# Common routing in batches during attention, rows scattered into expert order, the second set's ranks and list made between the common tiles

## The edit

Routing of the common set moves into the attention pipeline, in ten batches of 8, 4 or 2 images. A batch's softmax, winners, ranks and places are done in the steps after its last image. Each image's packed rows (normed rows, scale, row number, residual row; 452 numbers for 194) are read back and scattered into `sorted_rows` in expert order by two indirect transfers an image. Buffers of two tensors go from eight to six and five. `common` is a new function with a fixed count of 53 tiles: it loads its rows as contiguous blocks, adds the residual row in its last operation, and writes the output rows by plain indirect transfers. Bisection rounds 4 to 25, the ranks of the second set and its table run between the common tiles, and its list is written by GpSimd in four transfers a tile. In both sets the high and low parts of 192 inputs are packed as 128 + 64 + 64 rows, and layer 2 is three products of 192 columns. `unique` is the former `experts` with that packing.

```diff
-REGION = (NROW + TS - 1) // TS * TS
+REGION = (NROW + TS - 1) // TS * TS + TS
...
+DEEP = 5
+EARLY = 4
+LATE = (BISECT - EARLY + 1) // 2
+FOLD_AT = LATE + 10
+PLACE_FROM = FOLD_AT + 2
+PLACES = 4
...
+NCOL = 256
+META = NCOL
+HCOL = slice(NCOL + 4, NCOL + 4 + C)
+ROW = NCOL + 4 + C
...
+BATCHES = [(8 * b, 8) for b in range(7)] + [(56, 4), (60, 2), (62, 2)]
+GROUPS = 2 * max(c for _, c in BATCHES)
+STAGES = 3
...
-        expert_in = nc.dram_tensor("expert_in", [NROW, SROW], F32, kind="Internal").ap()
+        expert_in = nc.dram_tensor("expert_in", [NROW, ROW], F32, kind="Internal").ap()
+        sorted_rows = nc.dram_tensor("sorted_rows", [LIST, ROW], F32, kind="Internal").ap()
         w_parts = nc.dram_tensor("w_parts", [ALL_E * QE, 128, 2 * WC], F32, kind="Internal").ap()
-        lists = [nc.dram_tensor(f"lists{i}", [LIST, 1], U32, kind="Internal").ap() for i in range(SETS)]
-        logits = sb("logits", [T, NT, ALL_E])
...
-        scale_tiles = sb("scale_tiles", [T, NT, SETS])
-        tables = sb("tables", [1, SETS * COLUMNS], I32)
-        place_id = [sb(f"place_id{i}", [128, 2 * TABLE, 2], U32) for i in range(SETS)]
-        route(nc, sb, sem, psum, logits, lower, valid, lists, expert_in, scale_tiles, tables, place_id)
-        for n in range(SETS):
-            experts(nc, sb, sem, psum, n, identity, tables, lists, place_id, expert_in, w_parts, b1, b2, out)
+                  turns, tri, ident, w_experts, lower, valid, identity, expert_in, sorted_rows, w_parts, plan)
+        common(nc, sb, sem, psum, identity, plan, sorted_rows, unique_list, w_parts, b1, b2, out)
+        unique(nc, sb, sem, psum, identity, plan["tables"][:, COLUMNS:2 * COLUMNS], unique_list, expert_in, w_parts,
+               b1, b2, out)
...
+        turn_of = []
+        for j in range(IMAGES):
+            before = turn_of[j - 1] if j else 0
+            earliest = sum(BATCHES[batch_of(j)]) - 1 + LAST + 4
+            turn_of.append(max(earliest, before + (1 if before < IMAGES else j % 2)))
...
-                    sp.dma_start(rows[at.n:at.n + 1, :, :, 0:C].rearrange("b p t c -> (b p) t c"), n2[at.u % 2][:])\
+                    sp.dma_start(rows[at.n:at.n + 1].rearrange("b p t c -> (b p) t c"), packed[at.u % 2][:])\
                         .then_inc(rows_stored[at.u % 2], 16)
-                    rows = out.rearrange("(b t p) c -> b p t c", b=IMAGES, t=2)
-                    sp.dma_start(rows[at.n:at.n + 1].rearrange("b p t c -> (b p) t c"), h1[at.u % 2][:])\
-                        .then_inc(rows_stored[at.u % 2], 16)
...
+                def load_stage(j):
+                    b = batch_of(j)
+                    sp.wait_ge(meta_stored[b % 2], 16 * (b // 2 + 1))
+                    if j >= STAGES:
+                        sp.wait_ge(sorted_in[j % STAGES], 32 * (j // STAGES))
+                    sp.dma_start(stage[j % STAGES][:], expert_in.rearrange("(b t p) c -> b p t c", b=IMAGES, t=2)[j:j + 1]
+                                 .rearrange("b p t c -> (b p) t c")).then_inc(staged[j % STAGES], 16)
...
+                    for t in range(2):
+                        ins = act.activation(packed[at.u % 2][:, t, C:NCOL], h1[at.u % 2][:, t, C - (NCOL - C):C], ACT.Identity,
+                                             bias=shift[2][:, t:t + 1], scale=rstd[2][:, t:t + 1])
+                    ins.then_inc(n2_done, 1)
...
+                def batch_logits(b):
+                    if b is None:
+                        return
+                    n = tiles_of(b)[1]
+                    x_ = lg[b % 2]
+                    dve.wait_ge(o_read, uses_until(sum(BATCHES[b]) - 1 + LAST, O_USES["LG"] % SLOTS, O_USES))
+                    link(dve.tensor_reduce(each(top, n), by_set(x_, n), AX.X, ALU.max))
...
+                def batch_softmax(b):
+                    if b is None:
+                        return
+                    n = tiles_of(b)[1]
+                    dve.wait_ge(exp_out, b + 1)
+                    link(dve.tensor_reduce(each(total, n), by_set(prob, n), AX.X, ALU.add))
+                    link(dve.reciprocal(each(total, n), each(total, n)))
+                    link(dve.tensor_tensor(by_set(prob, n), by_set(prob, n), over(total, n), ALU.mult))
+                    link(dve.tensor_reduce(each(pmax, n), by_set(prob, n), AX.X, ALU.max))
+                    link(dve.reciprocal(each(total, n), each(pmax, n)))
+                    if b >= 2:
+                        dve.wait_ge(meta_stored[b % 2], 16 * (b // 2))
+                    dve.tensor_tensor(meta[b % 2][:, 0:n, 0:SETS], pmax[:, 0:n, :], total[:, 0:n, :], ALU.mult)\
...
+                def batch_argmax(b):
+                    if b is None:
+                        return
+                    g, n = tiles_of(b)
+                    link(dve.tensor_tensor(by_set(wgt, n), by_set(prob, n), over(pmax, n), ALU.is_equal))
+                    link(dve.tensor_tensor(by_set(wgt, n), by_set(wgt, n),
+                                           order[:].unsqueeze(1).to_broadcast([T, SETS * n, EXPERTS]), ALU.mult))
...
+                def batch_places(b):
+                    if b is None:
+                        return
+                    g, n = tiles_of(b)
+                    m = n * EXPERTS
...
+                    batch_logits(ending(s.n - LAST))
+                    batch_argmax(ending(s.n - LAST - 1))
+                    batch_places(ending(s.n - LAST - 2))
...
+                batch_softmax(last)
+                batch_argmax(last)
+                batch_places(last)
+                dve.tensor_copy(plan["number"][:], carry[:])
+                link(dve.tensor_tensor(plan["work"][0][:, 0:EXPERTS], carry[0:1, :], plan["base"][0:1, :], ALU.add))
+                dve.tensor_copy(plan["ends"][:], plan["work"][0][:, 0:EXPERTS]).then_inc(ends_ready, 1)
+                table_head(dve, link, plan, 0)
+                table_rows(dve, link, plan, 0)
+                table_flags(dve, link, plan, 0)
...
+                def sort_rows(j):
+                    b = batch_of(j)
+                    pool.wait_ge(staged[j % STAGES], 16 * (j // STAGES + 1))
+                    pool.wait_ge(pos_ready, b + 1)
+                    for t in range(2):
+                        g = 2 * j + t
+                        pool.indirect_dma_start(sorted_rows,
+                                                bass.IndirectOffsetOnAxis(ap=plan["pos_c"][:, g:g + 1], axis=0),
+                                                stage[j % STAGES][:, t, :], None, bounds_check=LIST - 1,
+                                                oob_is_err=False).then_inc(sorted_in[j % STAGES], 16)
...
-                for t in range(SCATTERS):
-                    pool.indirect_dma_start(lists[0],
-                                            bass.IndirectOffsetOnAxis(ap=place_id[0][:, t, 0:1], axis=0),
-                                            place_id[0][:, t, 1:2], None, bounds_check=LIST - 1, oob_is_err=False)\
-                        .then_inc(scattered, 16)
...
+                def load_rows(n):
+                    if n is None:
+                        return
+                    landed(sp, out_done, n - DEEP, 32)
+                    row = sp.value_load(table[0:1, n:n + 1], min_val=0, max_val=NULL_AT)
+                    sp.dma_start(rows[n % DEEP][:], sorted_rows[bass.ds(row, TS)].rearrange("(p n) c -> p n c", n=2))\
+                        .then_inc(rows_in[n % DEEP], 16)
...
+                def body(k):
+                    load_rows(tile(k))
+                    if k == 2:
+                        sp.wait_ge(empty_set, 2)
+                        sp.dma_start(unique_list.rearrange("(p n) o -> p (n o)", p=128), empty[:]).then_inc(list_set, 16)
+                        fold_rows(0, ids[:])
+                    if k == FOLD_AT:
+                        sp.wait_ge(pos_ready, 1)
...
+                def scatter(n):
+                    if n is None:
+                        return
+                    pool.wait_ge(ydone, n + 1)
+                    for i in range(2):
+                        pool.indirect_dma_start(out, bass.IndirectOffsetOnAxis(ap=idx_out[n % 2][:, i:i + 1], axis=0),
+                                                y[n % 2][:, i, :], None, bounds_check=NROW - 1, oob_is_err=False)\
+                            .then_inc(out_done[n % 2], 16)
...
+                def place_rows(t):
+                    if t == 0:
+                        pool.wait_ge(list_set, 16)
+                        for i in range(2):
+                            pool.wait_ge(folded_in[i], 16)
+                    pool.indirect_dma_start(unique_list, bass.IndirectOffsetOnAxis(ap=fold[1][:, t:t + 1], axis=0),
+                                            fold[0][:, t:t + 1], None, bounds_check=LIST - 1, oob_is_err=False)\
+                        .then_inc(placed, 16)
+                def body(k):
+                    scatter(tile(k - 4))
```

(136 more changed lines are left out.)

828 lines of the change are left out of this document (530 added, 298 removed).

## The computation

```python
capacity = int(CAP_FACTOR * N / EC)              # N = 64 * 197 = 12608 tokens, EC = 4
pc = softmax(h @ Wsc + bsc)
pmax_c, route_c = max(pc), argmax(pc)
dropped = _drop_mask(route_c, pmax_c, capacity)  # rank by pmax within an expert >= capacity
scale_c = (pmax_c / stop_gradient(pmax_c))[:, None]
common = _expert_mix(h, route_c, W1c, b1c, W2c, b2c, EC) * scale_c
pu = softmax(h @ Wsu + bsu)
pmax_u, route_u = max(pu), argmax(pu)
unique = _expert_mix(h, route_u, W1u, b1u, W2u, b2u, EU) * scale_u
out = common + dropped[:, None] * unique         # each expert: gelu(x @ W1 + b1) @ W2 + b2, 192 -> 768 -> 192
h = h + out                                      # the expert input is layernorm(h)
```

## Where the time went without the edit

| | |
|---|---|
| time, median of 3 runs | 2217.48 us (2216.54 to 2222.51) |
| profiled execution: time, span | 2222.03 us, 2220.3 us |
| mean granted clock of TensorE | 0.912 |
| busy share of the span: TensorE, weight loads, VectorE, ScalarE, GpSimd | 81%, 73%, 69%, 44%, 63% |

### Profiler output for the unedited kernel

One profiled execution on the slowest core, in us unless ns is written; L12 is line 12 of the kernel. 1 busy time (PEld: TensorE's weight loads), 2 busy tenths in 40 slices (PEclk: granted clock), 3 DMA queues, 4 the chain that ended last, 5 costly groups with the idle time before them and its releaser, 6 DMA issues. The chain is left out here.

```text
span 2220.3 us, 57137 instructions
## 1 busy us (share of the span) xinstructions
PE 1804.9 (81%) x18297; PEld 1621.6 (73%) x18297; DVE 1542.0 (69%) x3641; ACT 981.5 (44%) x1927; POOL 1401.7 (63%) x1727
## 2 busy tenths in 40 slices
PE   2799999999999999999998700059887987996996
PEld 2688888888888888888887500049887987886896
DVE  3578888888888888888886277626555664664665
ACT  2256666666666666666665300013232332232332
POOL 3456666666666666666664127747777777774464
PEclk9899999999999999999999555569999999898998
DMA  2455655565556555665563040043233453423642
GB/s 82 118 137 171 170 169 172 172 171 168 168 169 171 169 172 169 172 173 166 173 174 103 24 14 0 2 108 42 37 42 74 88 127 76 82 32 73 151 78 56
DMA packets 192525, 256.31 MB, mean 115 GB/s; under 512 B 72179, under 2 KB 151674, under 8 KB 192328
## 3 DMA queue, kind: packets, MB, share of 16 engines
q1 hardware_dynamic: 143048, 194.76, 32.2%
q0 software_dynamic: 34048, 24.54, 7.6%
q10 hardware_dynamic: 15232, 34.45, 5.5%
HBM read 314.85 MB, written 96.15 MB: 185 GB/s over the span
## 5 line engine op out<-in xcount | busy, mean ns | idle before, releaser
L939 DVE TENSOR_REDUCE s_row_max<-psum 100x4 f32<-100x800 f32 (+2 forms) x320 | 283.5, 902 | 65.7 <-PE psum L547 60.3
L774 ACT ACTIVATE s_p_k<-psum 100x800 f32<-100x800 f32 (+2 forms) x320 | 240.9, 778 | 132.1 <-PE psum L575 132.0
L1599 PE MATMUL psum<-s_e_w,s_e_act_hi 128*128 128x384 f32 x864 | 280.2, 389 | 21.9 <-DVE s_e_act_lo L1699 20.8
L1659 ACT ACTIVATE s_e_act<-psum,s_e_b 128x256 f32<-128x256 f32 x444 | 182.9, 471 | 236.0 <-PE psum L160 212.0
L1055 POOL TENSOR_SCALAR_AFFINE_SELECT s_p_k<-s_p_k 100x400 f32<-100x400 f32 (+2 forms) x320 | 193.1, 613 | 125.1 <-ACT s_p_k L774 124.9
L1020 POOL TENSOR_TENSOR s_rstd<-s_var_eps,s_minus_half 100x2 f32<-100x2 f32 x192 | 133.0, 693 | 203.1 <-DVE s_var_eps L884 203.1
L1520 POOL DMA_INDIRECT out_rows<-s_e_y,s_e_idx_out x140 | 226.7, 1620 | 49.6 <-issue 43.3
L158 PE MATMUL psum<-s_e_xt_hi,s_e_w 96*128 96x256 f32 x888 | 252.7, 285 | 0.0
L159 PE MATMUL psum<-s_e_xt_lo,s_e_w 96*128 96x256 f32 x888 | 249.8, 281 | 0.0
L160 PE MATMUL psum<-s_e_xt_hi,s_e_w 96*128 96x256 f32 x888 | 249.8, 281 | 0.0
L1648 ACT CAST s_e_xt_hi<-psum 96x512 fp32r<-96x512 f32 x76 | 44.3, 582 | 455.2 <-issue 255.9
(11 more groups left out here) (202 smaller groups left out, 5352.2 us busy)
## 6 DMA issues: line engine op xcount, KB each, us to landing
s_e_w<-w_parts ACTq DMA_DIRECT2D x152, 1152.0 KB
s_x_in<-in_x SPq DMA_DIRECT2D x64, 600.0 KB, 5.6
s_q_stack<-qk_dram SPq DMA_DIRECT2D x384, 75.0 KB, 2.6
s_k_stack<-qk_dram SPq DMA_DIRECT2D x384, 75.0 KB, 2.7
w_parts<-s_w_part SPq DMA_DIRECT2D x56, 384.0 KB
qk_dram<-s_qkt_hi SPq DMA_DIRECT2D x64, 300.0 KB, 2.7
qk_dram<-s_qkt_lo SPq DMA_DIRECT2D x64, 300.0 KB, 3.1
s_w_raw<-in_w_experts SPq DMA_DIRECT2D x56, 192.0 KB, 5.5
```

Of the source, the lines that this page charges most:

```text
L774: ins = act.activation(dst.rearrange("p (s a) q -> p a s q", a=2), t_banks[:, :, at0:at0 + (b - a) * n].rearrange("p a (s q) -> p a s q", ...
L939: ins = dve.tensor_reduce(rmax[at.u % 2][:, t, 0:HEADS].rearrange("p (a s) -> p a s", a=2)[:, :, a:b], s_banks[:, :, at0:at0 + (b - a) * n ...
L1599: pe.matmul(l2_bank[p][n], act_p[0][p][:, f, s], w2b[p][:, q, :, at:at + C], start=(f == 0), stop=False, skip_group_check=True)
L1659: ins = act.activation(act_f[tile.p][:, f, :], l1_bank[k][:, i, :], ACT.Gelu, bias=b1b[tile.p][:, f:f + 1])
```

## Measured

Run time went up by 2.8%.

The changed kernel takes 2286.31 us (median of 4 runs, 2270.47 to 2292.51) beside 2219.99 us for the kernel before (4 runs, 2216.54 to 2223.13): a ratio of 1.0283, 95% interval 1.0253 to 1.0314. It is slower; 2095 us was forecast. The profiled execution has a span of 2286.9 us and a mean granted clock of 0.9.

The account below looks back on a forecast made before the run. TensorE was taken to bound attention, with a gap of about 190 us before the experts. Terms -105 - 30 - 8 + 35 + 10 were put at about -100 to -130, giving 2095 us, 8 in 10 between 2040 and 2150.

Parts of the forecast that it names:

- -105: Gap between attention and experts: TensorE's gap of about 190 us shrinks to about 85 us, giving back 105 us.
- -30: Common set: 484 us against about 515, from 42 tiles at 8 us, 11 at 12.5 and 10 us of late rank work.
- -8: Second set of expert tiles: wins about 8 us.
- +35: Attention: charge for batch arithmetic on VectorE (some 7 us in each of ten batches), two scatters an image and heavier row traffic.
- +10: Between the two sets of expert tiles: a barrier costs 10 us.
- 3 us in a step of 17: Attention, GpSimd: two indirect scatters an image take 3 us in a step of 17; part of the 35 us charge.
- The way to "slower": Attention: scatters and in-order waits stretch each of 64 steps by over 2.5 us, giving some 2230 us; slower had chance 0.04.
- Two rounds between common tiles: Common set: 11 of 53 tiles hold two bisection rounds of 3.2 us each and take 12.5 us, VectorE's pace there.
- Tiles at 8 us: Common set: 42 of 53 tiles take 8 us, as gathers and list placing leave and layer 1 has 30 matmuls for 36.

## Afterwards

### Why the prediction was wrong

The forecast was 2095 us, faster by some 125 us; the kernel was slower by 66 us. **Attention is where it failed.** The stretch from the first to the last logits grew from 1122.1 to 1267.4 us, by 145 us, where 35 us had been charged. That alone eats the 108 us that the shorter hole between attention and experts gives. The main cause is the batch arithmetic on VectorE, which TensorE waits for and after which its clock falls, and beside it the row scatters on GpSimd. With the arithmetic left out attention was 74 us shorter, and with the scatters moved behind it 62.5 us shorter.

The forecast's terms, -105, -30, -8, +35 and +10, add up to -98 us, which is 2120; the 2095 took off 25 us more for which there was no term. Measured by the same stretches the terms came to -108, -4, +14, +145 and +20: attention is 110 us of the miss, and the two sets with the way between them are 59 us.

- **The hole: right in the difference.** It was to give 105 us, from 190 to 85, since the routing is done in batches and most rows are scattered before. From the last logits to the first tile's result there were 214.5 us, now 106.4: 108 us gained, from levels that were both some 20 us higher than stated. Attention paid for it.
- **"The slack is small, so I charge 35 us": the step that failed.** It was a guess where a sum was due. The work on VectorE was right: 7.4 us in a batch of eight, 8.6 with no scatters beside it, against the 7 put down. But its price is not its busy time less the engine's idle share. VectorE was idle for some 3 us of each 18.2 us step, yet no batch found any of it: in three steps of the trace before, its idle time is in pieces of 0.8 us at most, each at a wait for another engine, and everything behind the inserted work moves. With the scatters taken out of attention, three steps with a batch still took about 66.3 us for 54.6, 11.7 us for 8.6 us of work.
- **The clock was not in the sum.** In the kernel before, TensorE ran at a granted clock of 1.00 from 500 to 1065 us of attention. In a batch's steps it waits for VectorE for 2.7 to 3.3 us at a time, and in or shortly behind these waits the clock falls to its lower level. Over three such steps it is 0.88 on average, and the same 640 matmuls keep TensorE busy for 59.0 us and not 52.3. Of the 70 us that the arithmetic adds for the same 12,290 matmuls 39 are more busy time, at a clock of 0.95 for 0.99, and 31 idle time.
- **Position was taken for capacity on GpSimd.** "3 us in a step of 17" was counted against GpSimd's idle share. The two scatters stood ahead of the step's first root, for which ScalarE waits, and made each regular step 19.15 us for 18.2. In waits that GpSimd had anyway they cost much less: that edit alone took attention down by 33 us and the kernel to 2255.62 us. With no arithmetic beside them the scatters cost 72 us in all: some 44 at 0.95 us in each of 46 regular steps, 14 in the last six steps, where the pipeline drains, and 14 in single longer steps, whose cause was not separated.
- **The way to "slower" was named and priced too low.** The forecast said that the kernel ends slower if scatters and waits stretch each step by over 2.5 us, to some 2230 us. Attention grew by 145 us over 64 images, 2.3 us a step, and since the two sets gave back nothing, that was enough. A chance of 0.04 was far too low: what the trace had shown was a TensorE that is 95% busy in attention, idle for 28 of 565 us.
- **Two rounds between common tiles: mis-sized, and the overlap was none.** A tile with two bisection rounds was put at 12.5 us, VectorE's busy time. A tile with two rounds took 15.5 to 17.1: TensorE's counting matmul stands between the parts of layer 1 and waits up to 6 us for VectorE's count, so two chains of waits are added and not overlapped. With all 26 bisection rounds ahead of the tiles the common set took 53.6 us less, its first result came 45.1 us later, and the kernel took 2273.78 us, no more than with them between.
- **Tiles at 8 us, the common set 30 us faster: wrong.** Without rounds most common tiles take 8.6 to 9.4 us. The forecast counted layer 1's 30 matmuls for 36 and left out that layer 2 goes from 24 to 36 smaller ones. Layer 1 did lose six matmuls of 0.12 us, 0.7 us; layer 2 gave 0.6 back: 36 matmuls of 192 columns are 0.112 us apart, 4.0 us, where 12 pairs of 384 and 192 were 0.287 apart, 3.4 us. TensorE's busy time is 8.2 us a tile in both kernels (56.7 us for 484 matmuls of 70 a tile; 77.7 for 606 of 64). The common set took 533.5 us for the 484 put down; that it still was 4 us faster is luck in part, as before it took 537.6 us and not 515. The second set, forecast 8 us faster, was 14 us slower, and the way over to it took 20 us more for the 10 charged; no run here took these two apart.

VectorE's short operations have a large fixed part: 0.16 us for 16 values a row, 0.22 to 0.33 for 64, 0.69 for 512. With batches of four images for eight (17 batches for 10) attention took 37 us more. The Trainium skill, VectorE: DVE Perf Modes, section "The TRN2 errata — SBUF-src ops pay a fixed extra latency per instruction", gives (N + 151)/0.96 ns for an addition of two float32 tensors (tensor_tensor) with N values a row; by that, an estimate, 64 values take 0.22 us and 512 take 0.69 us. The trace agrees for operations of that kind: a product over 64 values takes 0.22 us, a comparison over 512 values 0.69 us. The figures above are the trace's durations.

### What to carry to other kernels

Work that would fill a hole behind a saturated pipeline is not free inside the pipeline. Where the bounding engine is 95% busy, price an insertion at no less than its full duration times the number of insertions, and add what the bounding engine's clock loses: here three steps grew by 11.7 us for 8.6 us of work. Look at which instruction stands right behind the insertion and who waits for it: the same two scatters cost 33 us less at places where their engine had been waiting. Before interleaving a dependent chain with tiles, compare it with running the chain alone; here the 22 rounds, 2.9 us each when they run alone, saved nothing by standing between the tiles.

### What the runs showed of the hardware

- The granted clock of TensorE falls with short waits. It was at its full level (1.00, 2.4 GHz) over steps whose longest wait was 0.9 us. Over three steps with waits of 2.7, 2.9 and 3.3 us and 10.4 of 69.4 us idle it was at its lower level (0.50, 1.2 GHz) for 17 us, 0.88 on average; each fall came in such a wait or within 2 us behind its end. In two other steps of the same trace it fell, at 1068 and at 1232 us, 2 us behind a wait of only 1.0 us; the length of one wait does not tell alone.
- Operations of VectorE can last much longer beside operations of GpSimd: four running sums over 16 values took 2.30 us for 0.71, and a copy of 4 values 0.98 us for 0.17, each ending with the operation of GpSimd beside it. That the one holds up the other is argued from the times.
- An indirect transfer of 100 rows of 452 numbers kept GpSimd for 1.0 to 1.07 us, with 0.3 us between two.
- In a row of matmuls of 192 columns with 128 weight columns each starts 0.112 us behind the one before it. In pairs, one of 384 and one of 192 columns take 0.287 us together, and matmuls of 256 columns are 0.118 us apart. At 192 columns with 100 weight columns, in attention, the distance is 0.09 us. That the weight load sets the distance where the columns are few is argued from these figures; no run changed the weight columns alone.
